# A recommendation tower: the order of a tile's samples in z, and of Gram units among the blocks of layer one

**Profiler page.** The page is one execution under the profiler, slowest core; times in us unless marked ns, Lnnn a source line. Parts: engine busy times, 40 slices in busy tenths (PEclk is TensorE's granted clock), DMA queues, the critical chain, the costliest instruction groups (busy, mean ns, idle before and its releaser), DMA issues.

```text
span 200.9 us, 2685 instructions
## 1 busy us (share of the span) xinstructions
PE 115.4 (57%) x1038; PEld 95.8 (48%) x1038; DVE 81.0 (40%) x153; ACT 79.4 (40%) x160; POOL 67.0 (33%) x75
## 2 busy tenths in 40 slices
PE   1799202920000390010069999765998968969695
PEld 0376102710000260000056678654987968969694
DVE  3799021612010050001197999393643460115600
ACT  7856105110100300210185986394673573135622
POOL 3777747777777787773000000000000000000000
PEclk9999955695555579555558999997699999999999
DMA  6487621252222128221009400000000000000000
GB/s 197 122 259 207 171 77 52 52 162 55 54 52 52 52 77 235 52 55 39 0 0 311 125 3 0 3 0 7 4 5 8 3 0 3 0 0 5 3 0 0
DMA packets 6304, 12.58 MB, mean 63 GB/s; under 512 B 2545, under 2 KB 3157, under 8 KB 6163
## 3 DMA queue, kind: packets, MB, share of 16 engines
q1 hardware_dynamic: 3971, 7.68, 12.9%
q0 software_dynamic: 2176, 4.46, 8.6%
q10 hardware_dynamic: 144, 0.26, 0.5%
HBM read 11.27 MB, written 0.00 MB: 56 GB/s over the span
## 4 chain that ended last, share of the span: by engine, by line
another core or an unknown queue 35%; PE 33%; ACT 19%; issue 7%; DVE 3%; DMA 2%; SPq 0%; ACTq 0%
PE ps L599 8%; ACT z L408 7%; PE ps L570 6%; PE ps L538 6%; PE ps L541 5%; ACT away L367 3%; PE ps L612 3%; DVE z L484 3%; ACT hot L375 3%; ACT emb_t L400 2%; ACT tab_hi L357 2%; DMA tab<-in_tbl_dram 2%; PE ps L554 2%; ACT emb_t L381 2%
## 5 line engine op out<-in xcount | busy, mean ns | idle before, releaser
L340 POOL DMA_INDIRECT rows<-in_tbl_dram,ids_i x68 | 66.2, 974 | 25.4 <-issue 22.7
L538 PE MATMUL ps<-hot,tab_hi 125*128 125x512 f32 x72 | 35.0, 486 | 55.6 <-ACT emb_t L381 28.3
L457 DVE TENSOR_SCALAR hot<-ps,row_no 125x512 fp32r<-125x512 f32 x54 | 37.6, 745 | 64.7 <-remote 42.3
L538 PEld LDWEIGHTS ps<-hot,tab_hi 125*128 125x128 f32 x72 | 17.3, 240 | 62.1 <-ACT emb_t L381 29.4
L541 PE MATMUL ps<-hot,tab_lo 125*128 125x512 f32 x72 | 33.7, 468 | 0.7 <-issue 0.7
L375 ACT ACTIVATE hot<-away 125x512 fp32r<-125x512 f32 x18 | 10.9, 625 | 45.1 <-remote 41.3
L484 DVE COPY z<-ps 32x112 f32<-32x112 f32 (+1 forms) x64 | 22.0, 344 | 15.0 <-PE ps L570 14.1
L408 ACT COPY z<-ps 32x112 f32<-32x112 f32 (+1 forms) x64 | 22.1, 345 | 12.2 <-PE ps L570 11.4
L570 PE MATMUL ps<-emb_t 128*64 128x52 f32 x512 | 18.6, 240 | 4.1 <-ACT emb_t L400 2.9
L570 PEld LDWEIGHTS ps<-emb_t 128*64 128x64 f32 x512 | 18.1, 157 | 5.2 <-ACT emb_t L400 3.4
L541 PEld LDWEIGHTS ps<-hot,tab_lo 125*128 125x128 f32 x72 | 17.0, 236 | 5.0 <-issue 1.2
(11 more groups left out here) (44 smaller groups left out, 80.2 us busy)
## 6 DMA issues: line engine op xcount, KB each, us to landing
tab<-in_tbl_dram SPq DMA_DIRECT2D x9, 448.0 KB
rows<-in_tbl_dram,ids_i POOLq DMA_INDIRECT x68
w_fold<-w_pair SPq DMA_DIRECT2D x1, 1024.0 KB
w<-in_W_top_dram SPq DMA_DIRECT2D x1, 512.0 KB
tab<-in_tbl_dram SPq DMA_DIRECT2D x9, 52.0 KB
x_rows<-in_r_dense_features_dram ACTq DMA_DIRECT2D x1, 256.0 KB, 2.9
w_x<-in_W_top_dram SPq DMA_DIRECT2D x1, 256.0 KB
h_t<-in_W_top_dram SPq DMA_DIRECT2D x1, 256.0 KB
```

The lines of the kernel that those rows point to most:

```text
L340: pool.indirect_dma_start(out=rows[:, t, gathered.index(f), :], out_offset=None, in_=tables[f - 1], in_offset=bass.IndirectOffsetOnAxis(id ...
L457: nc.vector.tensor_scalar(hot[0:RP, k % OHB], ps[0:RP, IDV + n % 2, :], row_no[0:RP, c:c + 1], None, ALU.is_equal).then_inc(hot_dve, 1)
L538: nc.tensor.matmul(bank, tab_hi[0:RP, n % SPLIT, c], one_hot, start=c == 0, stop=False)
```

**Old kernel.**

| | us |
|---|---|
| median of three runs | 202.89 |
| lowest, highest | 201.34, 202.96 |
| the profiled execution | 202.75 |
| its span in the trace | 200.9 |
| PE (TensorE matmul) busy in the span | 115.4 |
| DVE busy, ACT busy | 81.0, 79.4 |
| chain that ended last: an unknown queue / PE / ACT | 35% / 33% / 19% |

**Task.**

```python
e = stack([tbl_f[ids[:, f]] for f in range(26)], axis=1)      # (512, 26, 128)
combined = concatenate([dense[:, None, :], e], axis=1)        # (512, 27, 128)
inter = einsum('bfd,bgd->bfg', combined, combined)            # Gram matrix of each sample
z = concatenate([dense, inter[:, iu, ju], dense], axis=1)     # iu, ju: triu_indices(27, k=1)
h = maximum(z @ W_top1 + b_top1, 0)                           # 607 -> 512
h = maximum(h @ W_top2 + b_top2, 0)                           # 512 -> 256
y = h @ W_top3                                                # 256 -> 1
```

**Change tried.** Within a tile, the 128 columns of `z` (and of `x_t`, which layer one also reads) are no longer in the order of the samples, but by the place of a sample in its group of four: first the 32 samples with place 0, then those with place 1, and so on. The copies from PSUM to `z` run over the same elements in another order: the innermost axis was the feature (PSUM read with a step of 4 numbers, `z` written with a step of 128), and is now the group (PSUM read with a step of 52, `z` written in consecutive numbers, 8 of them from each bank). The store of `x_t` and the last copy to `y` carry the permutation and its inverse. In `ORDER`, g0 and g1 of tile 2 go ahead of x0; u0:2 and u1:2 are parted by x1 and l0:1; g1:3 and g2:3 go earlier; u0:3 and u1:3 are parted by x3.

```diff
 ORDER = [
     "h h g0:0 h g1:0 h g2:0 h g3:0 h g4:0 h h h",
     "u0:0 g0:1 u1:0 g1-4:1 u0-1:1",
-    "x0 l0-1:0 g0:2 l2-3:0 g1:2 e0 g2-4:2 y0 u0-1:2",
-    "x1 l0-3:1 e1 g0:3 y1 x2 l0-1:2 g1:3 l2-3:2 g2-4:3",
-    "u0-1:3 x3 e2 l0-1:3 y2 l2-3:3 e3 y3",
+    "g0-1:2 x0 l0-1:0 g2:2 l2-3:0 g3:2 e0 g4:2 y0",
+    "u0:2 x1 l0:1 u1:2 l1-3:1 g0:3 e1 g1:3 y1",
+    "x2 l0-1:2 g2:3 l2-3:2 g3-4:3 u0:3 x3 u1:3 e2 l0-1:3 y2 l2-3:3 e3 y3",
 ]
...
+    NG4 = P // GB
...
         def z_copies(t, u):
...
                     src = ps[32 * q:32 * q + SLOTS, bank:bank + 2, 0:BG * GC].rearrange(
-                        "p k (g c) -> p k g c", g=BG)[:, :, :, own + r:own + NCOL:4]
-                    dst = z[32 * r:32 * r + SLOTS, t % 2, 0:nq, u * UB:(u + 1) * UB].rearrange(
-                        "p n (k g b) -> p k g b n", k=2, b=GB)[:, :, :, q, :]
+                        "p k (g c) -> p k c g", g=BG)[:, :, own + r:own + NCOL:4, :]
+                    dst = z[32 * r:32 * r + SLOTS, t % 2, 0:nq, q * NG4 + u * UG:q * NG4 + (u + 1) * UG].rearrange(
+                        "p n (k g) -> p k n g", k=2)
                     yield q, src, dst
...
                 if f0 == 0:
-                    yield x_t[:, t], src[:, 0:P]
+                    yield (x_t[:, t].rearrange("p (q g) -> p q g", q=GB), src[:, 0:P].rearrange("p (g q) -> p q g", q=GB))
...
                     act.wait_ge(y_ps, t + 1)
-                    nc.scalar.copy(y[:, :, t], Y_PS[0:1]).then_inc(y_ready, 1)
+                    nc.scalar.copy(y[:, :, t].rearrange("a (g q) -> a q g", q=GB),
+                                   Y_PS[0:1].rearrange("a (q g) -> a q g", q=GB)).then_inc(y_ready, 1)
```

**After the run.** The edit saved 3.2% of the run time.

| | before | after |
|---|---|---|
| median, us | 202.93 (4 runs, 201.34 to 203.40) | 196.01 (4 runs, 195.50 to 197.08) |
| ratio after to before | | 0.968, 95% interval 0.9611 to 0.9748 |
| profiled execution, its span, us | 202.75, 200.9 | 195.50, 193.7 |

The change made the kernel about 7 us faster. Lines behind the edit have moved down by two or three: L408 of before is L410 of after, L484 is L487, L570 is L573, L599 is L602.

The account below looks back on a forecast made before the run. From 127.8 us on, the path was taken to alternate between PE and the copies it waits for, with the stores of groups. Terms of 1.2, 0.6, 1.0, 1.2, 1.3 and 1.1 sum to 6.4 us, giving 196.5 us, range 194.0 to 199.0.

Parts of the forecast that it names:

- The copies' length: Copies into z: consecutive writes bring one from 363 to about 250 ns, eight from about 2.9 to 2.05 us.
- The start of tile 1's Gram: Ahead of tile 1's units, two units' copies delay the stores; the start at 138.81 comes about 1.2 us earlier.
- The clock at tile 1's Gram: Tile 1's 128 Gram matmuls, 6.59 us against tile 3's 3.94: less PE idling ahead regains 0.6 of 2.65 us.
- The list's terms: Gains expected from the new step order around tiles 1 to 3: 1.0, 1.2, 1.3 and 1.1 us, some shared with copies.
- the spread of tile 2's groups: Ahead of tile 2's units: the new order spreads that tile's groups and saves about 1.0 us.
- the parting of tile 2's units: Layer one of tile 1: the 1.78 us Relu wait falls to about 0.4; with y1's earlier start, 1.2 us.
- the spread of tile 3's groups: Ahead of 180.85 us: spreading tile 3's groups removes the waits there, 1.3 us in all.
- x3 between the units: Stretch from 180.85 to 188.86 us: x3 between the units, with shorter copies, takes 1.1 us off.
- The strongest way to slower: Step-52 PSUM reads keep copies at 2.9 us, l1's Relu waits, clock drop costs 2.65: about 205 us; slower 0.02.

**Why the prediction was right in its time, and wrong in what it gave to the list.**

The main cause of the gain is the shorter copy into z. With the new order of samples and copies, but the old list of steps, the kernel took 195.30 and 195.81 us in two comparisons (ratios 0.9617 and 0.9675), about what it took with both parts (196.01 and 194.66 us, ratios 0.968 and 0.9631). With the new list alone it took 200.22 us (0.9841). In the traces, from the first Gram unit on and without tile 1's Gram, whose time changes with the clock, the kernel became 5.58 us shorter, and the new copies alone gave 4.99 of that.

**The copies' length was right, and for the reason given.** I read from the store of x_t (128 consecutive numbers, 268 ns) and of y (128 numbers with a step, 372 ns) that the stepped write costs, not the stepped read, and forecast about 250 ns; the copies of 112 numbers took 246 ns on ACT and 265 on DVE. With PSUM read as in the kernel after, but z written with a step of 4 numbers, a copy on ACT took 355 ns: (355 - 246) / 112 gives, as an estimate, about 1 ns for each number written alone. The step of the read costs nothing that this shows.

The Trainium skill, page "SBUF — State Buffer", section "Door 1: The DMA port swizzle", says that SBUF has lines of 16 bytes and that full rate needs at least two hits in a line; with a step of 4 float32 numbers every write is on a new line. The trace agrees: 355 ns with that step and 363 with a step of 128, 246 in runs of 8. No run wrote with a step of 2, so the width of the line itself is not shown here.

**The start of tile 1's Gram was right:** 1.2 us forecast, 1.30 measured (10.98 to 9.68 us from the first Gram unit). The copies alone give all of it (9.67), the list alone nothing.

**The clock at tile 1's Gram was mis-sized and its reason isn't borne out.** In the kernel before, the granted clock fell while PE idled just ahead of this Gram (1.00 from 136 to 137 us, 0.50 from 138 to 139), and I counted 0.6 us of gain, since PE would idle for less time; the stretch shortened by 1.10. But the old copies with the new list, with the same idling of PE ahead (1.10 us just before the Gram, 2.09 before that), took 5.27 us for these 128 matmuls where the kernel before took 6.59. The new copies with the old list took 3.94 in one profile and 5.44 in another. So the same instructions give different times here from one execution to the next, and how much of the 1.10 us is the change's stays open. Windows of one microsecond, kernel before first, then the new list alone, both of them inside this Gram (PE's busy time and count come first, the granted clock is the third number from the end):

```profile
142.00:143.00 1.00, 1.00 (x25) 1.00 (x23) 0.48 (x2) 0.48 (x2) 0.00 (x0) 0.50 0.05 11
```

```profile
142.00:143.00 1.00, 1.00 (x42) 1.00 (x39) 0.96 (x4) 0.96 (x4) 0.00 (x0) 1.00 0.02 1
```

One is still at 1.2 GHz (0.50) with 25 matmuls in the microsecond, the other is back at 2.4 GHz with 42. The Trainium skill, page "TensorE: Matmul & The Clock Gate", section "Part 1: The HAM clock gate (the "warmup" mystery)", says that where the clock changes varies from run to run of one kernel. The trace agrees: of the new copies with the old list, one profile has the clock at 1.00 through this Gram (3.94 us), the other has it at 0.50 from 137 to 140 us (5.44 us).

What this clock costs the whole kernel depends on the copies. These two profiles, with short copies, differ by 1.50 us in the Gram's stretch and by 1.56 in the sum from the first Gram unit. With the new list and long copies (z written with a step of 128 in one, of 4 in the other), two profiles differ by 1.24 in that stretch (5.19 and 6.43) and by 0.03 in the sum, since PE then waited 1.59 or 0.54 us for a store behind the copies. What the slow clock cost the kernel before is not shown.

**The list's terms were the step that failed.** I gave the spread of tile 2's groups 1.0 us, the parting of tile 2's units most of 1.2, the spread of tile 3's groups 1.3, and x3 between the units part of 1.1. Measured beside the copies alone, in times between starts of PE's work in the traces:

- Ahead of tile 2's Gram the change gained 1.33 us, of which the copies alone gave 0.64 and the list 0.69.
- In layer one of tile 1 the wait of 1.78 us fell to 0.19 with the units parted; but with the units together and the copies short, that wait was gone too, and the stretch up to x2 was shorter (12.31 against 13.04 us). The list puts another group of transposes into this stretch, 0.44 us, so I find no gain from parting the units once the copies are short. With the old copies the new list left 0.99 us of that wait.
- That group is then missing from the next stretch, which the list makes 1.09 us shorter (10.65 to 9.56). The two stretches together: 24.66 before, 22.96 with the copies alone, 22.60 with both. The list is worth 0.36 there, not 1.3 and more. The 1.3 was to come from the waits ahead of tile 3's Gram; one of 0.45 us did go, but the larger stayed at 1.09 in every trace: it is the store of the last group (0.59 us on ACT) and 0.46 us until PE starts, which the new list doesn't touch.
- Ahead of layer one of tile 3 I forecast 1.1; 0.93 came (8.01 to 7.08). The copies alone give 1.40 (6.61). x3 between the units costs 0.47: VectorE's copies of the first unit (2.16 us) are done 0.50 us before the second unit is, so x3 (0.64 us of PE) only makes the second unit's copies start later. Without x3 there, its sixteen copies run back to back in 4.35 us.

In sum, outside tile 1's Gram the copies gave 66.55 - 61.56 = 4.99 us and the list another 0.59 on top of them (61.56 to 60.97), where I had given the list more than 3. By itself, with the old copies, the list gave 2.08 us, and the copies by themselves 6.14, tile 1's Gram included; both together gave 6.68. Both work on the same waits behind copies, such as that of 1.78 us in layer one of tile 1 (0.99 with the list alone, gone with the copies alone), so their gains don't add.

The total came out right, 196.01 against 196.5 forecast, since I counted each wait once, whichever part removed it. Stretch by stretch, up to layer one of tile 3, I forecast 1.2, 0.6, 1.0, 1.2, 1.3 and 1.1 us, and 1.30, 1.10, 1.33, 0.97, 1.09 and 0.93 came. The clock's term is in part luck: with short copies that stretch took 5.31 to 5.42 us in three profiles and 3.87 in a fourth, where the clock didn't fall, so the same change could have come out about 1.5 us faster.

**The strongest way to slower didn't come**: the reads with a step of 52 numbers cost nothing that the copies show, as the 246 ns say.

**What to carry to other kernels.**

When a copy of float32 numbers from PSUM to SBUF has a choice of order, give the consecutive numbers to the SBUF write and let the PSUM read take the step: here that took 112 numbers from 363 to 246 ns on ACT and from 358 to 265 on VectorE; if the consumer is indifferent to the order of a batch's samples, permute them once and undo it at the smallest tensor. When two parts of a change remove the same wait, price the wait once and don't divide it by intention: undo one part at a time. After a shortening of the copies look again at steps that were put between them as filling; here x3 between two Gram units cost 0.47 us.

**What the runs showed that I had not expected.**

- The same instructions up to the end of tile 1's Gram gave 3.87, 5.37, 5.42 and 5.31 us for that stretch in four profiles with the short copies, and 6.52, 5.19 and 6.43 us in three with long ones. Single traces of such a stretch should not be compared without the clock beside them.
- A faster Gram of tile 1 is given back where the new list meets long copies: with a stretch of 5.19 or 6.43 us for it, tile 2's Gram began 27.48 or 27.56 us after the first Gram unit.
- Of the kernel with added transposes one execution took 169.83 us, some 25 us less than its three others, at a mean granted clock of 0.856 against 0.806 to 0.823. It left no trace; nothing here tells why, and no conclusion rests on it.
